# TensorE mixes a core's own rows into the expansion's PSUM bank, the last norm reads that bank, and VectorE adds the norms' epsilon

### Which function is being tuned?

```python
x = x + attention(layernorm(x), ctx, ctx, mask, ...)      # 16 heads of 8
x = x + gated_ffn(layernorm(x), ...)                      # 128 -> 384 -> 128
x = x + align(ctx, layernorm(x))     # dynamic time warping of 77 context rows on 512 rows, backtrack,
                                     # each row of x gets the sum of the context rows on its path
x = x + experts_top2(layernorm(x), ...)                   # 8 experts, 128 -> 256 -> 128
# layernorm(x) = (x - mean) / sqrt(var + 1e-5)
```

### Which lines change?

TensorE, before the expansion, multiplies two scaled identities (`PICK`, made on GpSimd during the attention) with the blocks of `X` and sums into bank 7; the expansion's matmuls add to that. Two stirs go. VectorE takes the statistics and normalises from bank 7, ScalarE copies bank 7 to `XO` after the normalising, and the first `add_out` waits for that copy. GpSimd's mixing of the rows goes, and so does VectorE's sum. For the second, third and fourth norm, VectorE adds epsilon behind `bn_aggr`, and GpSimd keeps only the power.

```diff
-        T1 = QN
+        PICK = sb("PICK", [P, 2, P])
...
 # GpSimd
             def rstd_of(n, t0, t1, done):
-                step.link(G.tensor_scalar(std[:, n, t0:t1], mv[:, n, t0:t1, 1], LN_EPS, None, ALU.add))
                 G.tensor_tensor(rstd[:, n, t0:t1], std[:, n, t0:t1], less_half[:, 0:t1 - t0], ALU.pow).then_inc(done, 1)
 
+            for j in range(2):
+                ins = G.tensor_scalar(PICK[:, j, :], ident[:, :], core_c[:, j:j + 1], None, ALU.mult)
+            ins.then_inc(c_pick, 1)
             for h in range(2):
                 pool.wait_ge(x1_ok, h + 1)
                 rstd_of(1, h * half, (h + 1) * half, pow_ok)
...
-            pool.wait_ge(f_ok, len(PAIRS))
-            at = [TILE.index(t) for t in range(Q)]
-            for q in range(QO):
-                G.tensor_scalar(XO[:, q, :], X[:, at[q], :], core_c[:, 0:1], None, ALU.mult)
-                ins = G.tensor_scalar(T1[:, q * D:(q + 1) * D], X[:, at[QO + q], :], core_c[:, 1:2], None, ALU.mult)
-            step.link(ins)
-            own = XO[:, :, :].rearrange("p q d -> p (q d)")
-            G.tensor_tensor(own, own, T1[:, 0:QO * D], ALU.add).then_inc(xo_ok, 1)
             pool.wait_ge(x3_ok, 1)
             rstd_of(3, 0, QO, pow3_ok)
...
 # ScalarE
             nc.scalar.activation(warm[:, 0:1], warm[:, 1:2], ACT.Silu)
+            act.wait_ge(on2_ok, QO)
+            copy(XO[:, :, :].rearrange("p q d -> p (q d)"), PS[:, 7, 0:QO * D]).then_inc(xo_ok, 1)
             act.wait_ge(oxT_ps, 1)
             copy(XOT[:, :], PS[:, 0, 0:QO * P]).then_inc(oxT_sb, 1)
...
 # VectorE, stats()
                 for t in range(t0, t1):
                     ins = V.bn_aggr(mv[:, n, t, :], bst[:, n, t, :])
+                if n:
+                    step.link(ins)
+                    ins = V.tensor_scalar(std[:, n, t0:t1], mv[:, n, t0:t1, 1], LN_EPS, None, ALU.add)
                 ins.then_inc(done, 1)
...
             dve.wait_ge(e_ps, 1)
-            dve.wait_ge(xo_ok, 1)
-            xo = XO[:, :, :].rearrange("p q d -> p (q d)")
-            step.link(V.tensor_tensor(xo, PS[:, 7, 0:QO * D], xo, ALU.add))
-            stats(XO[:, :, :], 3, 0, QO, x3_ok)
+            mixed = PS[:, 7, 0:QO * D].rearrange("p (q d) -> p q d", d=D)
+            stats(mixed, 3, 0, QO, x3_ok)
             dve.wait_ge(x3_ok, 1)
             dve.wait_ge(pow3_ok, 1)
             for t in range(QO):
-                normalise(XNO[:, t, :], XO[:, t, :], 3, t).then_inc(on2_ok, 1)
+                normalise(XNO[:, t, :], mixed[:, t, :], 3, t).then_inc(on2_ok, 1)
...
 # VectorE, add_out(e)
                 dve.wait_ge(y_ps, e + 1)
+                if not e:
+                    dve.wait_ge(xo_ok, 1)
...
 # TensorE, behind the transposes of the path's ends
-            stir(7, 2)
+            pe.wait_ge(c_pick, 1)
+            at = [TILE.index(t) for t in range(Q)]
+            for q in range(QO):
+                for j in range(2):
+                    mm(PS[:, 7, q * D:(q + 1) * D], PICK[:, j, :], X[:, at[QO * j + q], :], start=q == 0 and j == 0, stop=False,
+                       skip_group_check=True)
             pe.wait_ge(ld_rows, 32)
             pe.wait_ge(pm_ok, 1)
             for q in range(QO):
-                ins = mm(PS[:, 7, q * D:(q + 1) * D], PM[:, q * P:(q + 1) * P], CKP[:, :])
+                ins = mm(PS[:, 7, q * D:(q + 1) * D], PM[:, q * P:(q + 1) * P], CKP[:, :], start=False, skip_group_check=True)
             ins.then_inc(e_ps, 1)
             stir(2, 7)
```

More of the change, by code:

```diff
@@ L255, in build @@
         dld = [sem(f"dld{w}") for w in range(len(CUTS) - 1)]
-        c_eps, var_ok, std_ok, kss_ok, kst_ok, qss_ok, qst_ok, pow_ok, pow2_ok, pow3_ok, x3_ok = map(sem, (
-            "c_eps", "var_ok", "std_ok", "kss_ok", "kst_ok", "qss_ok", "qst_ok", "pow_ok", "pow2_ok", "pow3_ok", "x3_ok"))
+        c_pick, c_eps, var_ok, std_ok, kss_ok, kst_ok, qss_ok, qst_ok, pow_ok, pow2_ok, pow3_ok, x3_ok = map(sem, (
+            "c_pick", "c_eps", "var_ok", "std_ok", "kss_ok", "kst_ok", "qss_ok", "qst_ok", "pow_ok", "pow2_ok", "pow3_ok", "x3_ok"))
         rsub_ok, rexp_ok = map(sem, ("rsub_ok", "rexp_ok"))
```

### Where does the old version spend its time?

The page is one execution under the profiler, slowest core; times in us unless marked ns, Lnnn a source line. Parts: engine busy times, 40 slices in busy tenths (PEclk is TensorE's granted clock), DMA queues, the critical chain, the costliest instruction groups (busy, mean ns, idle before and its releaser), DMA issues.

```text
span 174.4 us, 2844 instructions; the slowest of 8 cores (170.2 to 174.4 us)
## 1 busy us (share of the span) xinstructions
PE 134.6 (77%) x1009; PEld 101.6 (58%) x1009; DVE 106.3 (61%) x416; ACT 44.8 (26%) x102; POOL 46.2 (26%) x106
## 2 busy tenths in 40 slices
PE   6726987896988778947999999997233348799993
PEld 2504875786977455725756767674112224599992
DVE  1587797421247556748988988825544444585553
ACT  4103471245463264311121212116000000222220
POOL 7699879999020301000000000005100001000000
PEclk9985599999999999975555555555555555879999
DMA  4779981000000000015000000000000000000001
GB/s 125 73 193 229 310 292 66 2 0 0 4 0 0 0 0 15 22 32 143 2 0 0 4 0 0 6 0 0 0 0 0 0 0 0 6 0 0 4 0 30
DMA packets 2534, 6.78 MB, mean 39 GB/s; under 512 B 494, under 2 KB 1752, under 8 KB 2264
## 3 DMA queue, kind: packets, MB, share of 16 engines
q1 hardware_dynamic: 2335, 6.28, 14.0%
q10 hardware_dynamic: 185, 0.32, 0.8%
HBM read 5.39 MB, written 1.21 MB: 38 GB/s over the span
## 4 chain that ended last, share of the span: by engine, by line
PE 57%; DVE 22%; DMA 9%; ACT 4%; issue 4%; SPq 1%; POOL 1%; POOLq 0%; DVEq 0%; ACTq 0%
PE PS L1029 53%; DVE hit L926 6%; DMA SM<-in_small_dram 5%; DVE WS L900 3%; DMA cost_skewed<-PT 3%; DVE MM L895 2%; ACT QT L487 1%; DMA PT<-cost_skewed 1%; DVE top L777 1%; PE PS L1133 1%; DVE K L715 1%; DVE qkw L703 1%; DVE bst L677 1%; PE PS L1066 1%; DVE XN L684 1%
## 5 line engine op out<-in xcount | busy, mean ns | idle before, releaser
L1029 PE MATMUL PS<-idle 128*128 128x512 bf16 (+1 forms) x54 | 20.2, 469 | 3.6 <-POOL idle L341 1.5
L1029 PE MATMUL PS<-WS,ident 64*64 64x128 f32 (+1 forms) x108 | 17.1, 405 | 3.7 <-DVE WS L900 2.9
L1029 PE MATMUL PS<-hs,blk 128*128 128x1 f16 x39 | 7.3, 187 | 14.2 <-DVE hit L926 14.2
L926 DVE SCALAR_TENSOR_TENSOR hit<-JH,PS,FT 128x16 f32<-128x16 f32 x39 | 10.1, 259 | 12.0 <-PE PS L1029 12.0
L900 DVE TENSOR_TENSOR_SCAN WS<-MM,WS,PT 64x64 f32<-64x64 f32 x43 | 14.8, 343 | 1.5
L473 POOL TENSOR_SCALAR XO<-X,AW 128x128 f32<-128x128 f32 x2 | 1.2, 611 | 53.3 <-DVE FX L881 53.3
L642 ACT ACTIVATE US<-PS,tiny 128x128 f16<-128x128 f32 (+1 forms) x14 | 5.1, 363 | 38.8 <-PE PS L1029 38.8
L1029 PEld LDWEIGHTS PS<-hs,blk 128*128 128x128 f16 x39 | 4.1, 105 | 17.4 <-DVE hit L926 17.4
L895 DVE TENSOR_TENSOR MM<-WS 64x64 f32<-64x64 f32 x53 | 11.3, 212 | 4.2 <-DMA PT<-cost_skewed 2.5
L1029 PEld LDWEIGHTS PS<-WS,ident 64*64 64x64 f32 x108 | 9.6, 202 | 5.7 <-DVE WS L900 4.4
L456 POOL TENSOR_SCALAR std<-mv 128x2 f32<-128x2 f32 x5 | 1.2, 232 | 43.0 <-DVE mv L680 43.0
(11 more groups left out here) (250 smaller groups left out, 311.0 us busy)
## 6 DMA issues: line engine op xcount, KB each, us to landing
MW<-in_moe_dram SPq DMA_DIRECT2D x1, 2048.0 KB, 13.3
MW<-in_moe_dram SPq DMA_DIRECT2D x1, 1028.0 KB, 14.5
cost_skewed<-W13L SPq DMA_DIRECT2D x2, 448.0 KB, 4.9
wi<-in_ffn_dram SPq DMA_DIRECT2D x1, 576.0 KB, 9.6
PT<-cost_skewed SPq DMA_DIRECT2D x1, 416.0 KB, 4.8
AW<-in_attn_dram ACTq DMA_DIRECT2D x1, 258.0 KB, 5.1
X<-in_x_dram SPq DMA_DIRECT2D x2, 128.0 KB, 3.8
CX<-in_ctx_dram SPq DMA_DIRECT2D x1, 243.5 KB, 4.9
```

The source lines that it names most:

```text
L926: V.scalar_tensor_tensor(hit[:, :, :], JH[:, :, :], came, bc(FT[:, i // RW:i // RW + NB, i % RW, i // RW].unsqueeze(2), [P, NB, 2]), ALU.i ...
L1029: return nc.tensor.matmul(o, l, r, start=start, stop=stop, **kw)
```

### How long did it take before?

| | us |
|---|---|
| median of 3 runs (lowest to highest) | 176.36 (175.85 to 182.62) |
| the profiled execution, its own time | 176.11 |
| its span, slowest core (all cores) | 174.4 (170.2 to 174.4) |
| TensorE busy | 134.6 (77%) |
| VectorE busy | 106.3 (61%) |
| ScalarE busy, GpSimd busy | 44.8, 46.2 (26% each) |
| granted TensorE clock, mean of the slowest core | 0.755 of full speed |
| one ScalarE copy, 128x256 from PSUM, mean (L487) | 0.370 |

### What was expected?

The kernel was taken as one serial chain where the change acts, throughput not mattering. Last norm about 0.45 us gained, FFN together nothing: about 0.4 us off 176.2, so 175.8 us, range 174.5 to 177.0.

### Faster or slower?

Faster: a run takes 0.59% less time than it did.

| | before | after |
|---|---|---|
| median of 12 runs (lowest to highest), us | 176.08 (175.35 to 182.62) | 174.89 (174.44 to 175.42) |
| span of the profiled execution, slowest core (all cores) | 174.4 (170.2 to 174.4) | 172.6 (169.7 to 172.6) |
| mean over the eight cores' spans | 172.46 | 171.28 |

The ratio is 0.9941 with an interval of 0.9921 to 0.9961: 0.7 to 1.4 us faster, 1.0 by the ratio and 1.2 by the medians. The ratio leaves out the few slow executions of either kernel, such as the one of 182.62 us.

What follows compares the result with a forecast made beforehand.

Steps and rivals of the forecast that it cites:

- GpSimd's old mixing ended long before it was needed, so its removal gives nothing.: GpSimd's mixing of the rows, beside the chain: taking it out was set to gain nothing.
- The last norm: From expansion to normalising: VectorE's sum and GpSimd's epsilon leave the chain, PSUM reads cost 0.1 us; about 0.45 us gained.
- VectorE's sum and the links around it: In the last norm: the sum leaves the chain, 0.43 us with 0.03 us behind it.
- Epsilon on VectorE: Last norm: 0.15 to 0.2 us on VectorE replaces about 0.3 on GpSimd with its link; 0.1 us gained.
- Statistics from PSUM: Last norm: statistics and normalising read PSUM, four instructions at about 0.03 us more each; 0.1 us lost in all.
- The mixing's fit ahead of the expansion: Four fp32 matmuls on TensorE, 1.20 us, just fit the 1.4 us before the expansion; at most 0.2 us sticks out.
- ScalarE's copy: ScalarE's new copy, 0.37 us, runs beside the 0.45 us of transposes and delays nothing.
- together nothing: Epsilon in the FFN: 0.1 us gained at the second norm, as much at the third, 0.2 us lost between.
- The second gain: Last half of the FFN's third norm: GpSimd's epsilon addition leaves the chain, 0.1 us gained.
- The granted clock: TensorE's clock, 0.50 during the first expert, may stay up with a shorter idle gap before the experts; worth 1 us.
- The forecast slower side: Altered TensorE pattern brings the fast clock later, experts' first part some 4 us longer at 0.50: 178.0 us; over 2% slower 0.02.

Runs made afterwards that it cites:

- the epsilon part alone: The kernel before with epsilon added on VectorE for the second, third and fourth norm, nothing else changed: ratio to before 1.0013 (0.9988 to 1.0038).
- the mixing part alone: The changed kernel with the epsilon addition put back on GpSimd: 174.23 us against 175.59 for before, ratio 0.9915 (0.9881 to 0.9949).

### Why was the prediction right in direction and range, and wrong on the main cause?

The forecast was 175.8 us, 0.4 us faster than before, in a range of 174.5 to 177.0; measured were 174.89 us, a ratio of 0.9941 (0.9921 to 0.9961), 0.7 to 1.4 us faster. That is more than twice the forecast gain. The main cause, 0.72 us of it, is that GpSimd's mixing no longer holds up VectorE at the start of the walk, a term that the forecast had set to nothing. Its own terms gave 0.19 us in place of 0.4. That the time fell into the range is in part luck: the range was made for the clock.

**The step that failed: "GpSimd's old mixing ended long before it was needed, so its removal gives nothing."** The mixing did end 23 us before its result was used. But it ran beside the first three of the 39 steps of the backtrack's walk, in which VectorE and TensorE wait for each other in turn, and VectorE's steps took 0.40, 0.29 and 0.75 us in place of 0.24. With the mixing gone the walk takes 20.80 us in place of 21.52, on every core: 0.72 us, the largest single term. Putting the same five instructions back into the changed kernel, with their result unused, brought 21.50 us back (ratio to before 0.9984, 0.9952 to 1.0017). Taking them out of the kernel before, with zeros in the place of their result and the own rows so missing from the output, gave 20.80 us and a ratio of 0.9951 (0.9922 to 0.9980). An engine that is off the path was judged by when its result is due; it should also have been judged by whom it meets while it runs. The profile of before had it: the walk's step had a mean of 259 ns on the page, over a median of 241.

The third step began together with GpSimd's sum of two SBUF tiles, at 122.01 us, and ended 0.03 us after it. The Trainium skill, page "SBUF — State Buffer", section "SBUF: two separate sides", says that VectorE and GpSimd share a pair of ports as an exclusive lock, held for the whole instruction, and that a VectorE operation with two SBUF inputs takes part in it. For the sum of two tiles this case's trace agrees, as far as GpSimd's rough spans tell. For GpSimd's instructions with one input tile it does not look like a full block: the second step started at 121.43 us inside a GpSimd instruction that ran from 121.33 to 121.93, and was 0.05 us longer, not 0.50. There the measurement decides.

**The last norm, forecast 0.45 us shorter: measured 0.55 (0.55 + 0.13 less, 0.13 more).** VectorE's sum and the links around it gave 0.55 us between the expansion and the statistics, 0.46 forecast. Epsilon on VectorE gave 0.13 us, 0.1 forecast. Statistics from PSUM cost nothing (0.49 us for two from either place, 0.06 us lost was the estimate); normalising from PSUM cost 0.73 in place of 0.60 us for two, more than the 0.06 estimated.

**The mixing's fit ahead of the expansion: right in effect, wrong in count.** The forecast took four matmuls at the expansion's 1.20 us for four pieces. They are eight pieces, 1.91 us. In the changed kernel they began while the transposes were still ending, and the expansion moved from 2.68 to 2.76 us behind the walk's end: 0.08 us, within the 0.2 us allowed.

**ScalarE's copy: right.** It ran from 148.34 to 148.72 us beside the transposes; the next copy began at 148.83.

**The FFN, "together nothing": 0.10 us lost, and 0.18 more in the wave.** The forecast set two gains of 0.1 us against one loss of 0.2. The first gain came: the second norm's first row is 0.13 us sooner. The loss came too: from there to the last residual it took 14.43 us in place of 14.20, 0.23 more, as VectorE adds epsilon twice where nobody had waited for GpSimd's addition. The second gain, at the third norm's last half, did not come, a reading of the chain that the forecast had wrong: those rows are normalised 0.13 us sooner behind the last residual, but the wave's first minimum, 3.40 us behind that residual in both kernels, waits for TensorE's transposes and not for the norm. The wave became 0.18 us longer, which nobody had forecast; with the epsilon part alone it became 0.12 us longer, and with the mixing part alone not (45.61 us against 45.63), so it comes with the epsilon part. It comes at one place of the wave, the same on all sixteen cores of the changed kernel and of the epsilon part alone: on the slowest core a scan begins there 0.44 us behind its forerunner in place of 0.27. Why is open. The epsilon part alone had a ratio of 1.0013 (0.9988 to 1.0038), the mixing part alone 0.9915 (0.9881 to 0.9949): the gain belongs to the mixing part.

**The granted clock, named as the uncertainty, "worth 1 us": it came out on the good side, for less.** From the first expert matmul to the end it took 22.5 to 22.6 us on cores whose clock was up, and 23.1 to 23.4 on those where it was at 0.50 during the first expert. In one profiled execution each, 10 of 24 cores were so slow in the three kernels without the mixing matmuls and with the old stirs, and 0 of 24 in the three kernels with them. From the first normalising to the end the mean over the cores fell by 0.46 us; 0.13 us was lost there to reading PSUM, so the clock gave 0.59.

Part of the cause is shown. Before, TensorE was idle for 0.57 us between the transposes of the path's ends and the expansion; the mixing matmuls leave no idle time there, and a third stir leaves 0.14 us. In the four kernels with either, the clock rose 3.5 to 6.8 us behind the walk's end on all 32 cores. In the four with the idle time left open it rose 5.5 to 12.3 us behind it, and later than 6.8 on 22 of 32 cores. Six of the ten slow cores were such late ones. On the other four the clock had risen in time and fell back within 4 us. Why it fell there is open: the idle times in between were at most 0.8 us, while it held through 1.17 us in the changed kernel and 1.50 us with the third stir, and with that stir one other core still lost it. With two more stirs behind the expansion, none of eight cores was slow, though the earlier idle time was left open. The Trainium skill, page "TensorE: Matmul & The Clock Gate", section "Part 1: The HAM clock gate", says that one kernel shows a different number of slow matmuls ahead of the rise from run to run, with the phase of the hardware's watch. The trace agrees in so far as the eight cores of one execution of the kernel before differ: the clock rose between 5.6 and 12.1 us behind the walk's end.

In the traces, all terms but the walk and the clock come to 0.19 us gained (0.13 + 0.55 + 0.13 less, 0.10 + 0.13 + 0.18 + 0.08 + 0.13 more), where the forecast had 0.4: its own terms were too good, above all for want of the wave's 0.18. The two that it left out or only named are worth 0.72 and, in the profiled executions, 0.59 us. That 0.59 is above what is typical. Over the timed executions, the mean of the eight cores' spans fell by 0.43 us (interval 0.15 to 0.71) in the changed kernel with GpSimd's five instructions put back, where the stretches other than the clock's account for about 0.20, and by 1.26 us (0.98 to 1.53) with the mixing part alone, where they account for about 1.05. That leaves some 0.2 us for the clock in both, which is not clear of zero. With 0.72 and 0.19 us it comes to 1.1 us, in the middle of the 0.7 to 1.4 measured.

The forecast slower side, a fast clock that comes later and 178.0 us, did not happen on any of the 24 cores with the mixing matmuls.

### What carries over to other kernels?

Work on GpSimd that no one waits for is not free while VectorE runs a serial chain: compare the mean with the median of a repeated instruction, and look at what GpSimd runs where the long ones are. Move such work to an engine that waits anyway, here TensorE's stirs, and let PSUM do the sum. A tiny instruction moved onto the engine that carries the chain pays only where the other engine was waited for; elsewhere it costs time on the chain, here 0.23 us for two of 0.17. And a shorter step gains only if what follows waits for it: look for what else that waits for.

### What did the runs show of the hardware that was not expected?

- GpSimd's sum of two SBUF tiles (128x256, 0.72 us) held a VectorE operation with two SBUF inputs for its whole length (0.75 us in place of 0.24); GpSimd's product of one tile with a column (128x128, 0.60 us) cost one that began within it 0.05 us, and one that began together with it 0.16.
- Reading 128x128 fp32 from PSUM in place of SBUF: the statistics took the same 0.49 us for two, the subtract-and-scale 0.73 in place of 0.60.
- The granted clock fell back within 4 us of its rise on three of eight cores of before, although TensorE's longest idle time in between was 0.56 to 0.71 us; it held through 1.17 us in the changed kernel, and through 1.50 us in the kernel before with a third stir.
- With TensorE's 0.57 us of idle time ahead of the expansion filled, the clock rose 3.5 to 6.8 us behind the walk's end on 32 of 32 cores; with it open, later than 6.8 us on 22 of 32.
